# One core, a selective scan and a linear attention: the y and du turns moved into the ring of state banks, the projections spread anew, carries in pairs, the Newton step in PSUM

## The chip, the cores and the metric

The program runs on one core of a Trainium2 chip. The metric is device time in microseconds (us) of one execution; the figure for a kernel is the median of several runs. TensorE, VectorE, ScalarE, GpSimd and SyncE have queues of their own, and each works its queue strictly in the order in which the program issues to it; semaphores are the only tie between them. In the rows below PE is TensorE's matmuls, PEld its weight loads, DVE VectorE, ACT ScalarE, POOL GpSimd and SP SyncE. The profile comes from one further execution under the hardware profiler.

## What is computed

Layer 0 is a Mamba block on 2 images of 4096 tokens and 512 channels; layer 1, which the change does not touch, is a linear attention on its result. Cut to what matters here:

```
h = dA * h + dBu                     # selective scan, per channel d (1024) and state n (16)
y = einsum('bdn,bn->bd', h, c_t)     # sum over the 16 states
...
xn = (xf - mu) * rsqrt(var + EPS) * ln_w + ln_b
xin, z = split(xn @ in_proj_w.T)     # 1024 + 1024 channels
xs = silu(causal_conv4(xin) + conv_b)
dt, Bm, Cm = split(xs @ x_proj_w.T)
delta = softplus(dt @ dt_proj_w.T + dt_proj_b)
y = (selective_scan(xs, delta, -exp(A_log), Bm, Cm) + xs * D_skip) * silu(z)
x = x + y @ out_proj_w.T
```

Inputs and outputs are float32.

## The kernel before

**Tiling.** Layer 0 runs over 16 chunks of 512 tokens. A chunk's 1024 inner channels are 8 tiles (`j`) of 128 partitions, and a tile has 16 states (`n`), so one pass over a chunk has 128 **slots**, `slot = 16*j + n`. In a pass the scan of chunk `c`, the front end of chunk `c+1` (norm, input projection, convolution, x projection) and the output projection of chunk `c-1` run interleaved. `chunk_loop` issues a front end alone, pass 0, a hardware loop over passes 1 to 14, pass 15 and the last projection.

**One slot.** DVE does one `tensor_tensor_scan` (L638) of 512 tokens. Its decay `exp(delta*A)` comes from ACT (L536); its inflow `delta*u*B` comes for 10 of the 16 states (`BY_TENSOR`) from PE, as 4 blocks of a product of the transposed `du_t` with a diagonal matrix (L704, "the inflow" below), for the other 6 (`BY_VECTOR`) from a DVE product (L625). POOL multiplies the state by C (L683), PE adds that into the bank `y_ps` (L815, "the sum"), ACT copies the last column of the state as carry for the next chunk (L516).

**Rings.** PE's inflow, or ACT's decay where DVE made the inflow, goes to one of three PSUM banks `x_ps`, in turn, two slots ahead: what slot `s` issues is for the scan of slot `s+2`, and it waits until the scan of slot `s-1` has freed the bank. States are in a ring of 4 (`hs`), products with C in one of 4 (`hc`).

**Once per tile.** After the last sum ACT copies y (L506, slot n = 2), PE turns it into the bank `pb` (L713, n = 3), DVE adds the skip (L594, n = 4), POOL gates it (L676, n = 5). `pb` also takes the z projection (L787, n = 5 to 8; ACT's tanh L510, n = 9; DVE's product L588, n = 10), the turn of `du = delta*u` (L720, n = 12; POOL makes du at n = 11, ACT copies it to `du_t`, L498, n = 13) and the dt projection (L776, n = 14), which the softplus of the next tile reads (L475 on, n = 0 to 9, POOL at 6, 8, 9).

**Once per pass.** The tables at the file's top give the slot of every projection matmul: `MEAN` and `VARIANCE` (4 each), `OUT_MM` (L804, 4 x 8), `IN_MM` (L757, 8 x 4), `X_MM` (L767, 8); each has 512 columns. After each group of `IN_MM` come ACT's copy and first tap (L448 to L454), three DVE taps (L573), tanh and silu (L461, L579). A Newton step for the reciprocal root (L552 to L560, slot 26) and the scaling (L563, slot 27) are DVE's. Within a slot ACT does all other work first, then the carry, then the decay.

The word "turn" stands for a transpose on PE throughout.

## Time and profile before

| | |
|---|---|
| median of 3 runs | 5342.18 us (5341.98 to 5363.9) |
| profiled execution | 5340.43 us |
| its span, first to last instruction | 5338.7 us |
| granted TensorE clock, mean | 0.973 |
| first scan to last scan of layer 0 | 174.4 to 4546.4 us |
| scan starts of pass 9, pass 10, pass 11 | 2647.0, 2927.1, 3202.9 us |

The profiled execution is 1.75 us under the median, so its rows stand for the runs. Layer 0's passes take most of the span; layer 1 is the last 800 us. Pass 10 (2927.1 to 3202.9 us, 275.8 us) is the one that the rows show by tile; the 15 passes from 174.4 us on, up to the start of the last at 4314.7 us, take 276.0 us each on average. Busy times overlap between engines, so no sum over engines means anything; the question in every stretch is which engine the others wait for.

### The profile page before, as it was taken

How to read it: one execution, taken by the hardware profiler on the slowest of the kernel's cores; microseconds unless marked ns; L12 is line 12 of the kernel's file. 1: busy time of each engine (PE TensorE's matmuls, PEld its weight loads, DVE VectorE, ACT ScalarE, POOL GpSimd, SP SyncE). 2: the span in 40 equal slices, each digit the busy share in tenths (PEclk: the TensorE clock that was granted, in tenths of full speed). 3: DMA queues.
4: the chain of work that ended last, by engine and by line, in shares of the span. 5: the costliest groups of instructions: out<-in, count | busy, mean ns of one | idle time of the engine just before them, and what ended most of it. 6: DMA issues, size and time to landing. Idle time of an engine off the chain costs nothing. (4 is left out here: it accounts for less than half of the span.)

```text
span 5338.7 us, 89822 instructions
## 1 busy us (share of the span) xinstructions
PE 4649.2 (87%) x26392; PEld 3406.2 (64%) x26392; DVE 3953.3 (74%) x4317; ACT 3672.1 (69%) x7235; POOL 3660.5 (69%) x2906
## 2 busy tenths in 40 slices
PE   2798989898989888989898989898898988798998
PEld 0566666666666666666666666666666667586786
DVE  4788878887888898888888888878788888212212
ACT  1677767677777776777777777767676767463563
POOL 1577777787777777777777787777777779332332
PEclk9999999999999999999999999999999999999999
DMA  5102020202020202010101010010102020322313
GB/s 188 52 2 68 2 67 3 65 5 65 5 65 5 61 9 61 9 57 13 57 13 57 13 39 31 28 42 12 58 2 68 1 64 1 111 67 92 113 56 110
DMA packets 119826, 245.63 MB, mean 46 GB/s; under 512 B 10496, under 2 KB 11648, under 8 KB 117728
## 3 DMA queue, kind: packets, MB, share of 16 engines
q1 hardware_dynamic: 110816, 222.30, 12.9%
q10 hardware_dynamic: 8448, 16.78, 0.9%
q8 instruction: 237, 3.88, 0.3%
q14 instruction: 325, 2.66, 0.2%
HBM read 204.44 MB, written 34.60 MB: 45 GB/s over the span
## 5 line engine op out<-in xcount | busy, mean ns | idle before, releaser
L683 POOL TENSOR_TENSOR hc<-hs,c_rows 128x512 f32<-128x512 f32 x2048 | 2626.2, 1299 | 996.9 <-DVE hs L638 930.9
L638 DVE TENSOR_TENSOR_SCAN hs<-da,carry,bank 128x512 f32<-128x512 f32 x1280 | 1623.0, 1268 | 133.0 <-PE bank L704 52.8
L704 PE MATMUL bank<-b_diag,du_t 128*128 128x128 f32 x10240 | 1414.1, 282 | 290.0 <-DVE hs L638 258.3
L815 PEld LDWEIGHTS bank<-identity,hc 128*128 128x128 f32 x8192 | 1010.6, 142 | 825.3 <-issue 720.2
L704 PEld LDWEIGHTS bank<-b_diag,du_t 128*128 128x128 f32 x10240 | 1269.4, 195 | 364.4 <-DVE hs L638 350.2
L815 PE MATMUL bank<-identity,hc 128*128 128x128 f32 x8192 | 1232.3, 276 | 58.7 <-ACT sp_l L506 39.4
L638 DVE TENSOR_TENSOR_SCAN hs<-bank,carry,hs 128x512 f32<-128x512 f32 x768 | 963.3, 1263 | 43.3 <-ACT bank L536 43.3
L536 ACT ACTIVATE da<-delta,neg_a 128x512 f32<-128x512 f32 x1280 | 910.7, 711 | 21.4 <-DVE hs L638 19.9
L516 ACT ACTIVATE carry<-hs,keep_now 128x1 f32<-128x1 f32 x2032 | 582.6, 287 | 327.1 <-DVE hs L638 320.9
L986 POOL TENSOR_TENSOR xg_low<-xg,xg_high 128x512 fp32r<-128x512 f32 x192 | 248.7, 1296 | 474.1 <-ACT xg_high L1010 466.6
L804 PE MATMUL bank<-xs,w_out 128*128 (+1 forms) x1024 | 520.5, 622 | 35.9 <-issue 34.3
L757 PE MATMUL bank<-xn,w_in 128*128 (+1 forms) x1024 | 524.8, 604 | 18.6 <-ACT xn L441 10.8
L625 DVE TENSOR_TENSOR hs<-bank,b_rows 128x512 f32<-128x512 f32 x768 | 518.2, 675 | 13.1 <-ACT carry L516 7.3
L787 PE MATMUL bank<-xn,w_in 128*128 (+1 forms) x1024 | 525.2, 595 | 0.0
L536 ACT ACTIVATE bank<-delta,neg_a 128x512 f32<-128x512 f32 x768 | 521.4, 679 | 0.5
L573 DVE SCALAR_TENSOR_TENSOR bank<-raw,w_conv,bank 128x512 f32<-128x512 f32 x384 | 288.4, 751 | 43.2 <-ACT bank L454 34.0
L804 PEld LDWEIGHTS bank<-xs,w_out 128*128 128x128 f32 x1024 | 180.7, 199 | 148.6 <-issue 143.5
L594 DVE SCALAR_TENSOR_TENSOR xs<-xs,skip,bank 128x512 f32 (+1 forms) x128 | 95.2, 744 | 220.8 <-PE bank L713 220.7
L651 POOL TENSOR_TENSOR sp_w<-sp_w,sp_e 128x512 f32<-128x512 f32 x128 | 163.4, 1276 | 136.0 <-ACT sp_w L490 136.0
L1010 ACT ACTIVATE xg<-xl,gn_bias,gn_scale 128x512 f32<-128x512 f32 x192 | 154.9, 807 | 138.3 <-DMA xl<-x 126.4
L510 ACT ACTIVATE zs<-bank 128x512 f32<-128x512 f32 x128 | 76.5, 597 | 233.9 <-PE bank L787 233.9
L1099 DVE COPY ek_t<-l_bank 128x512 f32<-128x512 f32 x64 | 44.3, 692 | 219.1 <-PE l_bank L1174 219.1
(157 smaller groups left out, 5987.8 us busy)
## 6 DMA issues: line engine op xcount, KB each, us to landing
c_rows<-b_and_c_rows SPq DMA_DIRECT2D x256, 256.0 KB, 3.4
xl<-x SPq DMA_DIRECT2D x48, 1024.0 KB, 5.6
b_rows<-b_and_c_rows SPq DMA_DIRECT2D x96, 256.0 KB, 3.7
c_rows<-in_x SPq DMA_DIRECT2D x8, 2048.0 KB, 8.5
xn<-in_x ACTq DMA_DIRECT2D x16, 1024.0 KB, 7.6
xres<-in_x SPq DMA_DIRECT2D x64, 256.0 KB, 2.9
x<-xres SPq DMA_DIRECT2D x64, 256.0 KB, 2.0
out<-keys SPq DMA_DIRECT2D x16, 1024.0 KB, 5.0
```

Of the source, the lines that this page charges most:

```text
L516: act.activation(carry[:, col:col + 1], hs[:, (n - 1) % H_RING, T - 1:T], ACT.Copy, scale=keep_now[:, 0:1]).then_inc(carried, 1)
L536: act.activation(x_ps[x][:, :] if nn in BY_VECTOR else da[:, x, :], delta[:, jn % 2, :], ACT.Exp, scale=neg_a[:, jn, nn:nn + 1]).then_inc( ...
L573: dve.scalar_tensor_tensor(in_ps[t % 2][:, :], raw[:, TAPS - 1 - s:TAPS - 1 - s + T], w, in_ps[t % 2][:, :], ALU.mult, ALU.add).then_inc(c ...
L625: dve.tensor_tensor(hs[:, nn % H_RING, :], du_ps[:, :], b_rows[:, v, :], ALU.mult).then_inc(dbu_ready, 1)
L638: dve.tensor_tensor_scan(hs[:, n % H_RING, :], decay, inflow, carry[:, STATE * j + n:STATE * j + n + 1], ALU.mult, ALU.add).then_inc(h_rea ...
L683: pool.tensor_tensor(hc[:, n % HC_RING, :], hs[:, n % H_RING, :], c_rows[:, n, :], ALU.mult).then_inc(hc_ready, 1)
L704: mm = pe.matmul(x_ps[target % STEPS % X_RING][:, q * P:(q + 1) * P], du_t[:, q * P:(q + 1) * P], b_diag[:, w, q, :], start=True, stop=True)
L757: mm = pe.matmul(in_ps[t % 2][:, :], w_in[:, ct, t * P:(t + 1) * P], xn[:, f % 2, ct, :], start=ct == 0, stop=ct == CT - 1)
L787: mm = pe.matmul(pb[:, :], w_in[:, ct, lo:lo + P], xn[:, c % 2, ct, :], start=ct == 0, stop=ct == CT - 1)
L804: mm = pe.matmul(out_ps[ct][:, :], w_out[:, k, ct * P:(ct + 1) * P], xs[:, o % 2, k, :], start=k == 0, stop=k == JT - 1)
L815: mm = pe.matmul(y_ps[:, q * P:(q + 1) * P], hc[:, ns % HC_RING, q * P:(q + 1) * P], identity[:, :], start=ns == 0 and q == 0, stop=ns == ...
L986: pool.tensor_tensor(xg_parts[1][:, u, ct, :], xg[:, ct % 2, :], xg_parts[0][:, u, ct, :], ALU.subtract).then_inc(lowered, 1)
```

## The change

Seven things, all in layer 0:

1. The turns of y and du leave `pb` and take places in the ring of three banks: `ring_bank` counts y after state 5 and du after state 13, so that a tile has 18 places. For the two states behind each of them (6, 7 and 14, 15) the bank comes free one scan later (`scans_before`). `du_t` gets two buffers.
2. Per-tile slots: y's copy 2 to 3, its turn 3 to 4, skip 4 to 6, gate 5 to 7; z's matmuls 5-8 to 2, 3, 6, 9, its product 10 to 12; du 11 to 10; softplus pieces by one or two slots.
3. `OUT_MM`, `IN_MM`, `X_MM` are spread otherwise; all four groups of `OUT_MM` use `pout`, `IN_MM` takes `in_ps = (pa, pa, pout, pa, pout, pa, pout, pa)`, `X_MM` takes `pout`.
4. Within a slot ACT does the carry and the decay first; carries are copied two columns at a time, every second slot.
5. `SUM_LAG` 2 to 3: PE adds a state three slots after its scan.
6. The Newton step works in the PSUM bank `pa`, and the second buffer of the squares is `raw`.
7. `out_last` counts the last output group's matmuls one by one, so that `xs` is freed tile by tile.

PE's order about the turn of y, tile 6 of pass 0 (L713 there, L718 now, is the turn; `hc` rows are sums, `b_diag` rows inflows, `w_x` and `w_in` rows projections), before:

```order
238 L704 MATMUL bank<-b_diag,du_t 128x128 x4
239 L767 MATMUL bank<-xs,w_x 128x512 x2
240 L815 MATMUL bank<-identity,hc 128x128 x4
241 L713 MATMUL bank<-identity,sp_l 128x128 x4
242 L767 MATMUL bank<-xs,w_x 128x512 x2
243 L815 MATMUL bank<-identity,hc 128x128 x4
244 L704 MATMUL bank<-b_diag,du_t 128x128 x4
```

and now:

```order
248 L742 MATMUL bank<-b_diag,du_t 128x128 x4
249 L790 MATMUL bank<-xs,w_x 128x512
250 L814 MATMUL bank<-xn,w_in 128x512
251 L846 MATMUL bank<-identity,hc 128x128 x4
252 L790 MATMUL bank<-xs,w_x 128x512
253 L814 MATMUL bank<-xn,w_in 128x512
254 L846 MATMUL bank<-identity,hc 128x128 x4
255 L718 MATMUL bank<-identity,sp_l 128x128 x4
256 L742 MATMUL bank<-b_diag,du_t 128x128 x4
```

The turn has moved from the head of slot 3 to the head of slot 4, straight ahead of the inflow for state 6, and two z matmuls stand ahead of it.

DVE's order about the skip, tile 4 of pass 0 (L638 and L659 are scans, L625 and L647 the DVE inflow, L594 and L609 the skip), before:

```order
148 L638 SCALAR_TENSOR_TENSOR hs<-bank,carry,hs 128x512
149 L638 SCALAR_TENSOR_TENSOR hs<-da,carry,bank 128x512
150 L594 SCALAR_TENSOR_TENSOR xs<-xs,skip,bank 128x512
151 L625 TENSOR_TENSOR hs<-bank,b_rows 128x512
152 L638 SCALAR_TENSOR_TENSOR hs<-da,carry,bank 128x512
```

and now:

```order
147 L647 TENSOR_TENSOR hs<-bank,b_rows 128x512
148 L659 SCALAR_TENSOR_TENSOR hs<-da,carry,bank 128x512
149 L594 SCALAR_TENSOR_TENSOR xs<-xs,bank 128x512
150 L659 SCALAR_TENSOR_TENSOR hs<-bank,carry,hs 128x512
151 L609 SCALAR_TENSOR_TENSOR xs<-xs,skip,bank 128x512
152 L659 SCALAR_TENSOR_TENSOR hs<-da,carry,bank 128x512
```

Two scans (states 4 and 5) that stood behind the skip now stand ahead of it.

ACT's order in slots 2 and 3 of the same tile (L516 and L424 are carries, L536 and L444 decays, L506 and L548 the copy of y, L461 and L503 a tanh), before:

```order
287 L483 ACTIVATE sp_e<-sp_e 128x512
288 L506 ACTIVATE sp_l<-bank 128x512
289 L516 ACTIVATE carry<-hs,keep_now 128x1
290 L536 ACTIVATE da<-delta,neg_a 128x512
291 L486 ACTIVATE sp_w<-sp_e,units 128x512
```

and now:

```order
248 L424 ACTIVATE carry<-hs,keep_now 128x2
249 L444 ACTIVATE da<-delta,neg_a 128x512
250 L528 ACTIVATE sp_w<-sp_e,units 128x512
251 L444 ACTIVATE bank<-delta,neg_a 128x512
252 L503 ACTIVATE xs<-bank 128x512
253 L532 ACTIVATE sp_w<-sp_w,units 128x512
254 L548 ACTIVATE sp_l<-bank 128x512
```

The decays for states 4 and 5 now stand ahead of the copy of y, which before was ahead of both, and one carry of two columns stands for two.

The diff, cut to its core (renamed bank operands, buffer shapes and the removed twins of moved code are left out):

```diff
-SUM_LAG = 2
+SUM_LAG = 3
...
-NORM, MEAN, CENTER = (4, 5, 9, 10), (6, 7, 10, 11), 15
-SQUARE, VARIANCE = (17, 20), (17, 18, 20, 21)
-RSTD, NEWTON, SCALE, AFFINE = 24, 26, 27, 29
-OUT_MM = ((0, 0, 1, 2, 3, 3, 9, 9), (12, 12, 13, 13, 14, 16, 16, 18), (25, 25, 26, 27, 28, 28, 29, 29),
-          (30, 32, 32, 33, 34, 35, 35, 36))
-OUT_ADD = (11, 20, 31, 38)
-IN_MM = ((41, 42, 43, 44), (48, 49, 50, 51), (52, 57, 57, 58), (60, 61, 62, 63), (67, 68, 73, 73), (75, 76, 77, 78),
-         (82, 83, 84, 89), (91, 92, 93, 94))
-TAP3, CONV, TANH, SILU = 1, 3, 5, 7
-X_MM, DBL, DT_SPLIT, B_TURN = (98, 99, 100, 102), 104, 105, 107
-DT_MM, SP_ABS, SP_EXP, SP_ROUND, SP_LN, SP_REST, SP_SUM, SP_DELTA = 14, 0, 2, 4, 5, 6, 8, 9
-DU, DU_TURN, DU_T, DU_COPY = 11, 12, 13, 15
-Z_MM, Z_TANH, Z_SILU = (5, 6, 7, 8), 9, 10
-Y_COPY, Y_BACK, Y_SKIP, Y_GATE = 2, 3, 4, 5
+Y_AFTER, DU_AFTER = 5, 13
+Y_BANK, DU_BANK = (Y_AFTER + 1) % X_RING, (DU_AFTER + 2) % X_RING
...
+def ring_bank(n):
+    return (n + (n > Y_AFTER) + (n > DU_AFTER)) % X_RING
...
+def scans_before(n):
+    return 2 if Y_AFTER < n <= Y_AFTER + 2 or n > DU_AFTER else 3
...
+NORM, MEAN, CENTER = (3, 4, 6, 7), (6, 8, 11, 12), 15
+SQUARE, VARIANCE = (17, 20), (18, 19, 21, 22)
+RSTD, NEWTON, SCALE, AFFINE = 24, 26, 27, 28
+OUT_MM = ((0, 0, 1, 3, 5, 6, 9, 10), (13, 16, 16, 18, 19, 21, 23, 24), (28, 29, 29, 32, 32, 35, 35, 38),
+          (42, 44, 45, 48, 48, 51, 51, 54))
+OUT_ADD = (12, 27, 41, 57)
+IN_MM = ((39, 41, 42, 44), (53, 54, 55, 57), (59, 60, 61, 62), (65, 66, 67, 68), (70, 71, 73, 74), (76, 77, 78, 80),
+         (82, 83, 84, 86), (88, 89, 90, 92))
+TAP3, CONV, TANH, SILU = 2, 4, 5, 7
+X_MM, DBL, DT_SPLIT, B_TURN = (94, 95, 96, 96, 97, 98, 99, 100), 102, 104, 105
+DT_MM, SP_ABS, SP_EXP, SP_ROUND, SP_LN, SP_REST, SP_SUM, SP_DELTA = 14, 0, 1, 3, 6, 4, 8, 9
+DU, DU_TURN, DU_T, DU_COPY = 10, DU_AFTER - 1, DU_AFTER, 15
+Z_MM, Z_TANH, Z_SILU = (2, 3, 6, 9), 10, 12
+Y_COPY, Y_BACK, Y_SKIP, Y_GATE = 3, Y_AFTER - 1, Y_AFTER + 1, 7
...
+            in_ps = (pa, pa, pout, pa, pout, pa, pout, pa)
+            bc_rows = sq[3 * RANK:, :]
+            squares = (sq[:, :], raw[:, 0:T])
...
+                            if scan and n % 2 == 0 and slot > 0:
+                                col = slot - 2
+                                act.wait_ge(h_ready, step)
+                                act.activation(carry[:, col:col + 2], hs[:, col % H_RING:col % H_RING + 2, T - 1],
+                                               ACT.Copy, scale=keep_now[:, 0:1]).then_inc(carried, 1)
...
+                            target = slot + 2
+                            if scan if target < STEPS else front:
+                                jn, nn = target // STATE % JT, target % STATE
+                                if nn == 0:
+                                    act.wait_ge(delta_ready, tile + 2)
+                                wait(act, h_ready, step + (3 - scans_before(nn) if nn in BY_VECTOR else 0) if scan else 0)
+                                if nn == Y_AFTER + 3 and nn in BY_VECTOR:
+                                    wait(act, y_skip, tile)
+                                act.activation(x_ps[ring_bank(nn)][:, :] if nn in BY_VECTOR else da[:, nn % X_RING, :],
+                                               delta[:, jn % 2, :], ACT.Exp,
+                                               scale=neg_a[:, jn, nn:nn + 1]).then_inc(da_ready, 1)
...
-                                    wait(act, out_mm, CT * c)
+                                    if project:
+                                        act.wait_ge(out_last, JT * (c - 1) + t + 1)
...
+                                    wait(act, dbu_mm, N_T * (nt - 1))
+                                    act.activation(du_t[:, jn % 2, :], x_ps[DU_BANK][:, :], ACT.Copy).then_inc(du_t_ready, 1)
...
-                                act.wait_ge(h_ready, prev + 1)
-                                act.activation(carry[:, col:col + 1], hs[:, (n - 1) % H_RING, T - 1:T], ACT.Copy,
-                                               scale=keep_now[:, 0:1]).then_inc(carried, 1)
...
-                                dve.tensor_tensor(sq[:, 1, :], sq[:, 0, :], sq[:, 0, :], ALU.mult).then_inc(newton, 1)
+                                dve.scalar_tensor_tensor(pa[:, :], pa[:, :], LN_EPS, sq[:, :], ALU.add,
+                                                         ALU.mult).then_inc(newton, 1)
                                 dve.wait_ge(newton, 4 * f + 1)
-                                dve.scalar_tensor_tensor(sq[:, 1, :], pa[:, :], LN_EPS, sq[:, 1, :], ALU.add,
-                                                         ALU.mult).then_inc(newton, 1)
+                                dve.tensor_tensor(pa[:, :], pa[:, :], sq[:, :], ALU.mult).then_inc(newton, 1)
                                 dve.wait_ge(newton, 4 * f + 2)
...
                                 dve.tensor_tensor(xn[:, f % 2, :, :], xn[:, f % 2, :, :],
-                                                  sq[:, 0:1, :].broadcast_to([P, CT, T]),
+                                                  pa[:, :].unsqueeze(1).broadcast_to([P, CT, T]),
                                                   ALU.mult).then_inc(scaled, 1)
...
+                            if n == Y_BACK and ((scan and j > 0) or (project and j == 0)):
+                                pe.wait_ge(y_copied, tile)
+                                if scan:
+                                    pe.wait_ge(h_ready, step)
+                                for q in range(BLOCKS):
+                                    mm = pe.transpose(x_ps[Y_BANK][:, q * P:(q + 1) * P],
+                                                      sp_l[:, q * P:(q + 1) * P], identity[:, :])
+                                mm.then_inc(y_back, 1)
+                            if n == DU_TURN and (front if j == 7 else scan):
+                                pe.wait_ge(du_ready, tile + 2)
+                                wait(pe, h_ready, step if scan else 0)
+                                for q in range(BLOCKS):
+                                    mm = pe.transpose(x_ps[DU_BANK][:, q * P:(q + 1) * P], du[:, q * P:(q + 1) * P],
+                                                      identity[:, :])
+                                mm.then_inc(du_turned, 1)
...
-                                wait(pe, h_ready, step + (target % STEPS < X_RING - 1))
+                                wait(pe, h_ready, step + 3 - scans_before(nn) if scan else 0)
+                                if nn == Y_AFTER + 3:
+                                    wait(pe, y_skip, tile)
                                 for q in range(BLOCKS):
-                                    mm = pe.matmul(x_ps[target % STEPS % X_RING][:, q * P:(q + 1) * P],
-                                                   du_t[:, q * P:(q + 1) * P], b_diag[:, w, q, :], start=True, stop=True)
+                                    mm = pe.matmul(x_ps[ring_bank(nn)][:, q * P:(q + 1) * P],
+                                                   du_t[:, jn % 2, q * P:(q + 1) * P], b_diag[:, w, q, :], start=True, stop=True)
                                 mm.then_inc(dbu_mm, 1)
...
-                            if n == Y_BACK and ((scan and j > 0) or (project and j == 0)):
-                                pe.wait_ge(y_copied, tile)
-                                if front if j == 7 else scan:
-                                    pe.wait_ge(dt_read, tile + 2)
...
-                            if n == DU_TURN and (front if j == 7 else scan):
-                                pe.wait_ge(du_ready, tile + 2)
-                                wait(pe, zs_ready, tile + 1 if scan else 0)
...
+                                    if ct == 0 and t == 0:
                                         pe.wait_ge(xn_ready, CT * (f + 1))
-                                        wait(pe, x2_ready, CT * (c - 1) + 4 - t)
-                                        if not project:
...
+                                    if ct == 0 and t == 2 and project:
+                                        pe.wait_ge(x2_ready, CT * c)
+                                    if ct == 0 and t == 1:
+                                        pe.wait_ge(xs_ready, JT * f + 1)
+                                    if ct == 0 and t > 2:
                                         pe.wait_ge(xs_ready, JT * f + t - 1)
...
                             if n == DT_MM and (scan if j < 6 else front):
-                                wait(pe, du_t_ready, tile + 2 if scan or j == 7 else 0)
+                                if scan:
+                                    pe.wait_ge(zs_ready, tile + 1)
...
                                     if k == 0 and ct > 0:
-                                        pe.wait_ge(x2_ready, CT * o + min(ct, 2))
-                                    if k == 0 and ct == 3 and front:
-                                        pe.wait_ge(newton, 4 * f + 2)
+                                        pe.wait_ge(x2_ready, CT * o + ct)
...
-                            if (scan and slot >= SUM_LAG) or (project and slot < SUM_LAG):
-                                js, ns = (slot - SUM_LAG) // STATE % JT, (slot - SUM_LAG) % STATE
-                                pe.wait_ge(hc_ready, step - SUM_LAG + 1)
+                            js, ns = (j, n - SUM_LAG) if n >= SUM_LAG else (j - 1, n - SUM_LAG + STATE)
+                            if scan if js >= 0 else project:
+                                done = STATE * (JT * c + js) + ns
+                                pe.wait_ge(hc_ready, done + 1)
```

## Rows read from the trace of the kernel before

**Rows 1.** Busy time and share of the span, the profile's first part.
```profile
PE 4649.2 (87%) x26392; PEld 3406.2 (64%) x26392; DVE 3953.3 (74%) x4317; ACT 3672.1 (69%) x7235; POOL 3660.5 (69%) x2906
```
**Rows 2.** Pass 10, tiles 0 to 7: stretch, length, busy us by engine, PEclk.
```profile
2927.10:2966.10 39.00, 35.46 (x184) 23.49 (x183) 27.80 (x28) 25.82 (x51) 25.03 (x20) 0.96 0.25 78
2966.10:3006.80 40.70, 35.57 (x201) 24.56 (x200) 33.10 (x34) 30.76 (x57) 29.12 (x21) 1.00 0.04 14
3006.80:3039.50 32.70, 31.04 (x193) 22.93 (x193) 27.56 (x30) 22.52 (x47) 26.00 (x21) 1.00 0.05 17
3039.50:3071.10 31.60, 30.02 (x177) 21.14 (x176) 29.45 (x33) 26.05 (x55) 25.91 (x21) 1.00 0.00 1
3071.10:3103.40 32.30, 29.17 (x186) 21.85 (x185) 30.10 (x34) 25.55 (x55) 26.70 (x23) 1.00 0.00 1
3103.40:3135.50 32.10, 28.36 (x180) 21.05 (x179) 29.36 (x33) 25.76 (x55) 26.15 (x22) 1.00 0.00 1
3135.50:3171.30 35.80, 31.68 (x189) 22.99 (x187) 27.96 (x31) 25.75 (x53) 25.76 (x22) 0.95 0.01 3
3171.30:3202.90 31.60, 23.12 (x154) 18.72 (x154) 29.24 (x34) 21.59 (x43) 27.35 (x23) 0.96 0.53 158
```
**Rows 3.** Waits: who, for whom, us in total, times, longest.
```profile
PE bank L704 <- DVE hs L638: 258.3, 228, 5.5
...
DVE xs L594 <- PE bank L713: 220.7, 109, 3.9
...
DVE zs L588 <- ACT zs L510: 147.4, 98, 2.4
```
**Rows 4.** Timeline of PE in pass 10, without idle: start, length, line.
```profile
3043.13 1.06 PE L704 MATMUL bank<-b_diag,du_t 128*128 128x128 f32 x8
3044.02 1.02 PE L757 MATMUL bank<-xn,w_in 128*128 x2
3044.88 0.60 PE L815 MATMUL bank<-identity,hc 128*128 128x128 f32 x4
3045.32 0.60 PE L713 MATMUL bank<-identity,sp_l 128*128 128x128 f32 x4
```
**Rows 5.** Timeline of DVE in pass 10, the same stretch.
```profile
3046.74 0.68 DVE L625 TENSOR_TENSOR hs<-bank,b_rows 128x512 f32<-128x512 f32 x1
3047.34 1.27 DVE L638 TENSOR_TENSOR_SCAN hs<-da,carry,bank 128x512 f32<-128x512 f32 x1
3048.53 1.26 DVE L638 TENSOR_TENSOR_SCAN hs<-bank,carry,hs 128x512 f32<-128x512 f32 x1
3049.70 2.31 DVE L573 SCALAR_TENSOR_TENSOR bank<-raw,w_conv,bank 128x512 f32<-128x512 f32 x3
```
**Rows 6.** Timeline of PE at the start of pass 10.
```profile
2930.85 3.56 PE L804 MATMUL bank<-xs,w_out 128*128 x4 [3.54 <-issue]
...
2939.50 1.88 PE L804 MATMUL bank<-xs,w_out 128*128 x4
```
**Rows 7.** Timeline of ACT at the start of pass 10.
```profile
2930.88 0.69 ACT L475 ACTIVATE sp_e<-bank,b_dt 128x512 f32<-128x512 f32 x1 [4.71 <-issue]
```
**Rows 8.** Groups by line, 100 to 4430 us: count, busy us, mean ns, idle.
```profile
L516 ACT ACTIVATE carry<-hs,keep_now 128x1 f32<-128x1 f32 x1962 | 562.5, 287 | 315.3 <-DVE hs L638 309.1
...
L494 ACT ACT_TABLE_LOAD x125 | 160.4, 1283 | 2.2
...
L560 DVE TENSOR_TENSOR sq<-sq 128x512 f32<-128x512 f32 x16 | 24.4, 1524 | 0.6
L552 DVE TENSOR_TENSOR sq<-sq 128x512 f32<-128x512 f32 x16 | 21.4, 1341 | 24.3 <-ACT sq L434 24.3
...
L554 DVE SCALAR_TENSOR_TENSOR sq<-bank,sq 128x512 f32<-128x512 f32 x16 | 11.1, 692 | 0.6
```
**Rows 9.** Timeline of the front end alone, PE's input projections of two groups.
```profile
121.97 3.70 PE L757 MATMUL bank<-xn,w_in 128*128 128x512 f32 x8 [2.24 <-DVE xs L579]
...
126.72 3.70 PE L757 MATMUL bank<-xn,w_in 128*128 128x512 f32 x8 [1.05 <-DVE xs L579]
```

More of the change, by code:

```diff
@@ L635, in vector_chunk @@
                                     wait(dve, hc_ready, step + 1 - H_RING)
-                                    wait(dve, carried, step + 1 - H_RING)
-                                    decay, inflow = da[:, x, :], x_ps[x][:, :]
+                                    wait(dve, carried, pairs_done(-H_RING))
+                                    decay, inflow = da[:, n % X_RING, :], x_ps[ring_bank(n)][:, :]
                                 dve.tensor_tensor_scan(hs[:, n % H_RING, :], decay, inflow,
@@ L784, in tensor_chunk @@
                                         pe.wait_ge(dt_read, tile + 2)
-                                    wait(pe, y_skip, tile)
+                                    else:
+                                        pe.wait_ge(zs_ready, tile)
                                 lo = INNER + j * P
```

134 lines of the change are left out of this document (58 added, 76 removed).

## Prediction

> **What bounds the kernel now.** I read the shares of busy time first [rows 1]: PE 87%, DVE 74%, ACT and POOL 69% each, so PE is nearest to full, but no engine is. Then one pass by tiles [rows 2]. In tiles 0 to 3 PE is busy 35.46 of 39.00, 35.57 of 40.70, 31.04 of 32.70 and 30.02 of 31.60 us. In tiles 4 and 5 PE and DVE are level, 28 to 30 of 32 us. Tile 6 takes 35.80 us though neither has more work than in tile 5 (the granted clock is 0.95 there). In tile 7 DVE has 29.24 of 31.60 us, PE only 23.12. Over the pass PE is busy 244 and DVE 235 of 275.8 us (sums of the rows). The third view says why they don't fill it [rows 3]: PE waits 258.3 us for scans, DVE 220.7 us for the turn of y and 147.4 us for z's tanh. Two engines of nearly equal load stand in turn, each behind the other's in-order queue. So the bound is the larger of the two in each tile, plus what is lost in handing over.
>
> **Unit costs.** From start to start, PE takes 0.89 us for an inflow, 0.86 for a 512-column matmul and 0.44 for a sum; a turn is as long as a sum [rows 4]. DVE takes 0.60 for its inflow, 1.18 for a scan, some 2.2 for the three taps (2.31 with the overlap) [rows 5]. A tile's fixed work on PE is 10 inflows, 16 sums, 4 z matmuls, 2 turns and a dt projection (0.3, my estimate from the sum's row): 8.9 + 7.0 + 3.4 + 0.9 + 0.3 = 20.6 us. Tile 3 adds 12 projection matmuls: 30.9 counted, 30.02 measured in 31.60 [rows 2], so a tile full of PE work runs about 0.8 us over its count. DVE's fixed work is 16 scans, 6 inflows, skip and z: 18.9 + 3.6 + 1.3 = 23.8 us.
>
> **The change part by part.**
>
> *The spread.* Counted from the tables, the projection matmuls of tiles 0 to 7 were 17, 16, 11, 12, 8, 8, 8, 0 and are 13, 14, 12, 13, 11, 11, 6, 0; 80 either way. At 0.86 each PE now has 31.8, 32.6, 30.9, 31.8, 30.1, 30.1, 25.8 and 20.6 us. Nothing is saved in sum. What moves out of tiles 0, 1 and 6 goes to tiles 4 and 5, where DVE is the longer one.
>
> *y.* The DVE wait for the turn is 220.7 us in 109 waits, 2.02 each [rows 3]. Turn and skip now have two slots between them, so a scan and an inflow more as cover, 1.18 + 0.60 [rows 5]. I take the wait as gone but for 0.25 us. Next is the inflow for state 6: it stands behind the turn, and its bank is now free only after scan 4. From then DVE has scan 5 and the skip, some 1.85 us, PE 0.89: 0.95 to spare. What is queued behind PE's new wait at slot 4 is that inflow, a projection and a sum, and DVE's scan 6 waits for them. The copy that it waits for takes about 0.7 us (an ACT instruction of that shape took 0.69 [rows 7]); from the last sum in slot 2 PE has z, a projection and a sum to do, 0.86 + 0.86 + 0.44, so it is hidden; in a slot 3 without a projection the cover is 1.3.
>
> *z.* 147.4 us in 98 waits, 1.5 each [rows 3]. Three slots now lie between the last matmul and the product where two did, 1.2 to 1.8 us more. Gone.
>
> *The Newton step.* Two products of two SBUF operands took 1341 and 1524 ns, the one with a PSUM operand 692 [rows 8]. At 692 the step is 1.5 us shorter a pass; the bounds are no gain and 1.5. I take 1.5, by the nearest row, and it counts only in tile 1. The Trainium skill, "VectorE: DVE Perf Modes", section "The TRN2 errata", charges a PSUM source 62 cycles more than an SBUF one, which would be 0.19 us more for the three operations that gain one (an estimate from that table), against this part; the rows here say the opposite. The Trainium skill's "GPSIMD Engine Reference", section "1. Specifications", names contention of GpSimd with VectorE instructions that read two SBUF inputs, and these two rows fit that.
>
> *Carries in pairs.* 562.5 us of ACT's time [rows 8] are nearly halved. ACT is 69% busy [rows 1], so I cost it at nothing; the cover is that DVE needs a carry only three slots later.
>
> *The logarithm.* It costs ACT two table loads of 1.28 us a tile [rows 8], now in slots 6 and 7, ahead of the decay for state 9. From the skip on, with 0.69 for each pass over a tile [rows 7]: decay 0.7, load and logarithm 2.0, load and decay 2.0, so 4.7, against DVE's two scans, an inflow and another scan, 4.1: 0.6 us may be lost in a tile that DVE bounds. In tile 4 the first tap of the convolution lands in the same slot, two such passes and two short copies, an estimated 1.8 us more: 2.4 at most, and I take 1.8.
>
> *The edge of the loop.* PE stands 3.54 us [rows 6], ACT 4.71 [rows 7], and the four matmul halves after it take 3.56 against 1.88 us later [rows 6]: the 1.2 GHz level after the idle stretch, 2.4 GHz after. Both stay: 3.5 + 1.7 us in tile 0.
>
> *Tile 1.* Newton (4 x 0.69), scaling (four times 0.60, as long as four inflows) and now the second output's add with its statistics (2 x 0.6) fall into slots 26 and 27 of DVE. Adding unit costs slot by slot from slot 16, PE has done slots 16 to 27 after 25.8 us and DVE ends scan 27 after 29.0: du's turn in slot 28 waits 3.2 us, and all of PE's queue behind it.
>
> *Nothing either way:* du one slot earlier, `du_t` twice, `out_last`, the sum's lag. The lag makes POOL wait for the sum four states back one slot longer; POOL has 26 of 32 us [rows 2], which covers it; else 0.44 us a slot.
>
> *Ends.* In the front end alone groups 0 and 1 share a bank, so one more step of 4.75 us stands in line [rows 9], and the last output group waits for an add: +5.5 us in all, once.
>
> **Sum.** Tile 0: 31.8 + 3.5 + 1.7 = 37.0. Tile 1: 32.6 + 0.8 + 3.2 = 36.6. Tile 2: 30.9 + 0.8 = 31.7. Tile 3: 32.6. Tile 4 by DVE: 23.8 + three taps 6.6 + three silus 1.8 = 32.2, + 1.8 = 34.0. Tile 5: 30.1 on PE, 30.0 on DVE, + 1.2 = 31.3. Tile 6 by DVE: 23.8 + 2.2 + 0.6 + 0.6 = 27.2, + 0.8 = 28.0. Tile 7 keeps its 31.6 [rows 2]. That is 262.8 us against 275.8, 13.0 a pass; mainly tile 6 (7.8), tile 1 (4.1) and tile 0 (2.0), while tile 4 loses 1.7. Over 14 loop passes, and half for each of passes 0 and 15, which lack one side's work: 15 x 13.0 = 195. The profiled execution took 5340.43 us: 5340.4 - 195 + 5.5 = 5151; it lies 1.75 under the median, so **5153 us**.
>
> **The rivals.**
>
> *Packed.* The handing over costs nothing: each tile takes the larger count, 37.0, 32.6, 30.9, 31.8, 32.2, 30.1, 27.2, 31.6 = 253.4, 22.4 a pass, 15 x 22.4 - 5.5 = 330 less: 5012 us. For it: waits that exceed a slot vanish with one slot more. Against: PE lacks a slot of freedom at four states a tile.
>
> *Slower: the wait of y moves to PE.* At slot 4 PE would wait 2.02 us, what DVE waits now [rows 3], if ACT came late with the copy, which now stands behind the decays for states 4 and 5; scan 6 then waits a further 0.89. That is 2.9 a tile against 1.6 gained (13.0 / 8), over 120 tiles 156 us, so 5500. It decides from 1.6 us a tile. Against it: the cover of 2.2 us above.
>
> *No change.* The waits only change places: PE's 258.3 us for scans [rows 3] grow by what DVE no longer waits, at the inflows for states 6 and 7 and du's turn, 1.6 us a tile: 5340 or so.
>
> *A weaker gain.* Half of that: 5260 to 5315.
>
> **How the numbers follow.** Forecast (5080 to 5260) 0.47; packed (under 5080) 0.22; weaker 0.10; no change 0.10; slower 0.11. Faster by over 0.5% (27 us, about what a measurement of this kernel tells from no change) is 0.79, within 0.10, slower 0.11. The range is 4985 (packed, 27 us on) to 5320, which leaves out the slower case, most of no change.
>
> **What would show it.** Tile 6 at 28 and tile 1 under 38 us; DVE's waits for the turn of y and z's tanh under 40 us each; PE's wait at slot 28 near 3 us; the Newton step's four operations all near 0.7 us; tile 7 unchanged. Wrong if PE's new first wait is for ACT's copy, or tiles 2 and 3 grow by more than 1.5 us.

## The result, and the profile after

The changed kernel takes **5274.06 us** (5267.98 to 5285.28), the kernel before, timed beside it, 5342.08: a ratio of 0.9869 with a 95% interval of 0.9842 to 0.9896. The prediction said 5153, in a range of 4985 to 5320. Sign and range held; the gain is 68 us where 189 were forecast.

The page of the kernel after begins with the shares of busy time (engine, busy us, share of the span of 5272.2 us, instructions), to set beside [rows 1]:

```profile
PE 4649.4 (88%) x26392; PEld 3440.3 (65%) x26392; DVE 3947.5 (75%) x4317; ACT 3497.5 (66%) x6211; POOL 3635.1 (69%) x2906
```

ACT has 1024 instructions fewer, from the paired carries, and 175 us less to do; the rest of the work is nearly what it was. So the question is where the waits went. The windows of pass 10, tiles 0 to 7, answer to [rows 2] (stretch, length, busy us of PE, PEld, DVE, ACT and POOL, granted clock, DMA share, GB/s):

```profile
2895.70:2933.80 38.10, 35.30 (x196) 24.36 (x195) 27.86 (x28) 23.42 (x41) 25.91 (x21) 0.96 0.24 77
2933.80:2971.50 37.70, 31.10 (x173) 21.34 (x172) 30.29 (x33) 27.22 (x46) 26.35 (x21) 1.00 0.04 15
2971.50:3004.50 33.00, 33.00 (x204) 24.60 (x203) 27.70 (x29) 24.83 (x47) 27.59 (x22) 1.00 0.02 9
3004.50:3035.90 31.40, 29.87 (x172) 20.95 (x171) 28.99 (x33) 21.56 (x40) 25.03 (x20) 1.00 0.03 10
3035.90:3068.80 32.90, 31.79 (x197) 23.57 (x196) 31.59 (x36) 26.17 (x51) 25.91 (x21) 1.00 0.00 1
3068.80:3104.10 35.30, 31.36 (x181) 22.49 (x180) 32.38 (x38) 28.13 (x55) 26.77 (x23) 0.95 0.01 1
3104.10:3136.70 32.60, 28.18 (x174) 21.43 (x173) 26.31 (x28) 21.76 (x40) 25.92 (x21) 0.96 0.01 3
3136.70:3168.90 32.20, 25.68 (x173) 21.23 (x172) 29.28 (x35) 19.76 (x34) 26.80 (x22) 0.94 0.53 159
```

Tiles 1 and 6 got shorter (40.70 to 37.70, 35.80 to 32.60), tile 5 longer (32.10 to 35.30), and tiles 5 to 7 now show a granted clock of 0.94 to 0.96. Taken as means over the 14 passes of the loop, between the first scans of the tiles (this is the measure for all tiles from here on):

| tile | 0 | 1 | 2 | 3 | 4 | 5 | 6 | 7 | pass |
|---|---|---|---|---|---|---|---|---|---|
| before | 38.65 | 41.74 | 32.70 | 31.60 | 32.76 | 32.55 | 35.83 | 31.13 | 276.96 |
| forecast | 37.0 | 36.6 | 31.7 | 32.6 | 34.0 | 31.3 | 28.0 | 31.6 | 262.8 |
| after | 37.88 | 38.04 | 33.03 | 31.38 | 32.94 | 35.25 | 31.82 | 32.07 | 272.39 |

Tiles 5 and 6 hold 7.8 us of the 9.6 by which the pass misses its forecast. Outside the passes the ends are near a draw: the first scan starts 11.6 us later (186.0 against 174.4 us; 5.5 forecast for all ends), the last pass is 8.3 us shorter.

The waits after (who, for whom, us in total, times, longest) stand beside [rows 3]:

```profile
PE bank L742 <- ACT du_t L540: 183.9, 101, 3.1
PE bank L742 <- DVE hs L659: 95.6, 124, 4.3
...
ACT bank L444 <- DVE hs L659: 443.0, 228, 4.5
...
POOL hc L704 <- PE bank L846: 434.4, 466, 3.1
...
DVE xs L609 <- PE bank L718: 143.5, 77, 5.0
...
DVE zs L603 <- ACT zs L552: 4.9, 15, 0.3
```

L742 is the inflow, L540 ACT's copy of the turned du, L444 the decay, L704 POOL's product with C, L846 the sum, L609 the skip, L603 z's product, L659 the scan. PE's wait for scans fell as hoped and z's wait is gone, but two waits are new: PE for the copy of du (25.4 us before), POOL for the sum (53.6 before).

The first can be followed in the last quarter of tile 5. ACT, from the timeline (start, length, line, out<-in, idle before):

```profile
3095.65 0.70 ACT L444 ACTIVATE bank<-delta,neg_a 128x512 f32<-128x512 f32 x1 [1.47 <-DVE hs L659]
3098.02 0.69 ACT L444 ACTIVATE bank<-delta,neg_a 128x512 f32<-128x512 f32 x1 [1.67 <-DVE hs L659]
3098.65 0.58 ACT L540 ACTIVATE du_t<-bank 128x512 f32<-128x512 f32 x1
```

and PE at the same time:

```profile
3094.32 0.60 PE L725 MATMUL bank<-identity,du 128*128 128x128 f32 x4
...
3095.62 1.04 PE L846 MATMUL bank<-identity,hc 128*128 128x128 f32 x8
3099.35 1.66 PE L742 MATMUL bank<-b_diag,du_t 128*128 128x128 f32 x8 [2.69 <-ACT du_t L540]
```

The turn of du is done before 3095. Its copy could start there, but it stands in ACT's queue behind the decays for states 14 and 15. With du in the ring, these may only be written once scans 12 and 13 have freed their banks, one scan later than other decays, so ACT stands for 1.47 and 1.67 us, the copy starts at 3098.65, and PE idles 2.69. What follows on PE is dearer too, as two windows around the idle time show (columns as above):

```profile
3095.00:3099.35 4.35, 1.66 (x10) 0.94 (x9) 4.35 (x6) 2.03 (x5) 3.20 (x3) 1.00 0.01 2
3099.35:3104.00 4.65, 4.65 (x20) 3.41 (x21) 3.69 (x5) 4.58 (x11) 1.43 (x2) 0.63 0.00 0
```

After a stretch in which PE was busy 1.66 of 4.35 us the granted clock is 0.63 on average, that is for the most part the 1.2 GHz level, and the eight blocks of two inflows take 1.66 us. The clock's rows at that level that begin in layer 0's passes sum to 270 us, against 205 before.

### The profile page after: what moved, and what is told of

It is laid out like the page before. It is cut to its first block and busy times, and to the rows that moved or that the text cites. A ratio compares the mean times of both kernels' runs of the same rounds, so it can differ in the third digit from the quotient of the medians.

```text
span 5272.2 us, 90572 instructions
## 1 busy us (share of the span) xinstructions
PE 4649.4 (88%) x26392; PEld 3440.3 (65%) x26392; DVE 3947.5 (75%) x4317; ACT 3497.5 (66%) x6211; POOL 3635.1 (69%) x2906
## 3 DMA queue, kind: packets, MB, share of 16 engines
q8 instruction: 237, 3.88, 0.3%
## 5 line engine op out<-in xcount | busy, mean ns | idle before, releaser
L704 POOL TENSOR_TENSOR hc<-hs,c_rows 128x512 f32<-128x512 f32 x2048 | 2598.1, 1278 | 931.9 <-DVE hs L659 456.7
L659 DVE TENSOR_TENSOR_SCAN hs<-da,carry,bank 128x512 f32<-128x512 f32 x1280 | 1630.9, 1274 | 213.7 <-PE bank L742 110.4
L742 PE MATMUL bank<-b_diag,du_t 128*128 128x128 f32 x10240 | 1425.2, 284 | 282.3 <-ACT du_t L540 183.9
L742 PEld LDWEIGHTS bank<-b_diag,du_t 128*128 128x128 f32 x10240 | 1287.6, 197 | 347.4 <-issue 178.2
L846 PEld LDWEIGHTS bank<-identity,hc 128*128 128x128 f32 x8192 | 1016.9, 144 | 664.4 <-issue 558.3
L846 PE MATMUL bank<-identity,hc 128*128 128x128 f32 x8192 | 1251.3, 277 | 17.0 <-ACT sp_l L548 12.3
L444 ACT ACTIVATE da<-delta,neg_a 128x512 f32<-128x512 f32 x1280 | 906.1, 716 | 192.0 <-DVE hs L659 190.4
L659 DVE TENSOR_TENSOR_SCAN hs<-bank,carry,hs 128x512 f32<-128x512 f32 x768 | 962.3, 1266 | 0.5
L444 ACT ACTIVATE bank<-delta,neg_a 128x512 f32<-128x512 f32 x768 | 526.3, 685 | 555.0 <-DVE hs L659 443.0
L647 DVE TENSOR_TENSOR hs<-bank,b_rows 128x512 f32<-128x512 f32 x768 | 518.3, 675 | 73.2 <-POOL hc L704 56.1
L832 PE MATMUL bank<-xs,w_out 128*128 (+1 forms) x1024 | 534.7, 626 | 29.9 <-issue 27.6
L424 ACT ACTIVATE carry<-hs,keep_now 128x2 f32<-128x2 f32 x1008 | 292.6, 290 | 241.5 <-DVE hs L659 238.7
L814 PEld LDWEIGHTS bank<-xn,w_in 128*128 128x128 f32 x1024 | 174.6, 191 | 123.0 <-issue 122.4
L609 DVE SCALAR_TENSOR_TENSOR xs<-xs,skip,bank 128x512 f32 (+1 forms) x128 | 94.5, 739 | 143.5 <-PE bank L718 143.5
```

The source lines that it names most:

```text
L424: act.activation(carry[:, col:col + 2], hs[:, col % H_RING:col % H_RING + 2, T - 1], ACT.Copy, scale=keep_now[:, 0:1]).then_inc(carried, 1)
L444: act.activation(x_ps[ring_bank(nn)][:, :] if nn in BY_VECTOR else da[:, nn % X_RING, :], delta[:, jn % 2, :], ACT.Exp, scale=neg_a[:, jn, ...
L647: dve.tensor_tensor(hs[:, nn % H_RING, :], du_ps[:, :], b_rows[:, v, :], ALU.mult).then_inc(dbu_ready, 1)
L659: dve.tensor_tensor_scan(hs[:, n % H_RING, :], decay, inflow, carry[:, STATE * j + n:STATE * j + n + 1], ALU.mult, ALU.add).then_inc(h_rea ...
L704: pool.tensor_tensor(hc[:, n % HC_RING, :], hs[:, n % H_RING, :], c_rows[:, n, :], ALU.mult).then_inc(hc_ready, 1)
L742: mm = pe.matmul(x_ps[ring_bank(nn)][:, q * P:(q + 1) * P], du_t[:, jn % 2, q * P:(q + 1) * P], b_diag[:, w, q, :], start=True, stop=True)
```

## The experiments

Three theories stood at the start. **A**: the copy of du is late by ACT's order. **B**: the sum that lags by three states, with products in a ring of four, makes POOL stand, and du and the inflows with it. **C**: the end of the front end, spread into tiles 5 and 6, costs there. All times are medians, all ratios are against the kernel before, timed beside the run.

| run | us | ratio, 95% interval | loop pass |
|---|---|---|---|
| changed kernel | 5274.06 | 0.9869 [0.9842, 0.9896] | 272.39 |
| e1_du_t_slot13 | 5211.43 | 0.9768 [0.9742, 0.9795] | 268.71 |
| e2_du_t_slot12 | 5280.32 | 0.9892 [0.9865, 0.992] | 273.04 |
| s2_sum_lag_2 | 5228.02 | 0.9806 [0.978, 0.9832] | 268.37 |
| c1_old_tail | 5224.02 | 0.9794 [0.9768, 0.9819] | 268.62 |
| b1_three_together | 5141.94 | 0.9627 [0.9611, 0.9643] | 263.93 |
| b2_free_inflow | 5142.29 | 0.9626 [0.961, 0.9642] | 264.42 |
| b3_second_add_later | 5159.44 | 0.9659 [0.9643, 0.9675] | 265.02 |
| n1_newton_sbuf | 5302.26 | measured once | 274.54 |
| z1_old_z_slots | 5300.07 | 0.992 [0.9892, 0.9949] | 274.06 |
| h1_old_output_slots | 5196.92 | 0.9716 [0.9685, 0.9746] | 267.54 |
| k1_single_carries | 5168.66 | 0.9667 [0.9639, 0.9695] | 265.90 |
| l1_log_one_slot_earlier | 5124.91 | 0.9589 [0.956, 0.9618] | 262.64 |

**ACT's copy of du ahead of one decay.** The copy moves from the end of ACT's slot 13 to its head:

```diff
@@ scalar_chunk, head of the slot
+if n == DU_T and (front if j == 7 else scan):
+    act.wait_ge(du_turned, tile + 2)
+    wait(act, dbu_mm, N_T * tile)
+    act.activation(du_t[:, (j + 1) % JT % 2, :], x_ps[DU_BANK][:, :], ACT.Copy).then_inc(du_t_ready, 1)
 if scan and n % 2 == 0 and slot > 0:
```

> The changed kernel (5274 us), in which ACT copies the turned du ahead of the decay for state 15 instead of behind it. Theory A (PE stands for that copy, 11.1 us a pass, because it is queued behind decays that wait for scans 12 and 13): the inflow for state 0 still waits for scan 13, so only 1.3 of the 2.7 us of a stall comes back, in four tiles of eight: some 5 us a pass, 15 x 5 = 75, so 5200; PE's wait for the copy falls from 183.9 us to under 60, its wait for scans rises. Theory B (POOL, which waits 434 us for the sums since they lag by three states, is what makes du and the inflows late): within 15 us of 5274. Theory C (the end of the front end, laid into tiles 5 and 6, is what costs): within 15 us of 5274.

Measured: 63 us less, 3.7 a pass. Its waits of PE, and the window of tile 6 in pass 10:

```profile
PE bank L742 <- DVE hs L659: 215.3, 258, 4.2
...
PE bank L742 <- ACT du_t L424: 5.8, 16, 0.8
```

```profile
3062.96:3092.63 29.67, 26.55 (x178) 20.64 (x177) 26.10 (x28) 21.61 (x39) 25.20 (x21) 1.00 0.01 4
```

The copy (L424 now) is waited for 5.8 us in place of 183.9, and a part of that has become a wait for scans, as A said. Tile 6 falls from 31.82 to 29.66 with the clock at 1.00; rows at 1.2 GHz that begin in tile 6 fall from 82 to 7 us, in all passes from 270 to 174. So A holds, as one of several causes, and the low clock of tile 6 went with these stalls.

**The copy another slot earlier.** `n == DU_T` becomes `n == DU_TURN`, and the inflow loses a wait:

```diff
-wait(pe, h_ready, step + 3 - scans_before(nn) if scan else 0)
+if nn > 0:
+    wait(pe, h_ready, step + 3 - scans_before(nn) if scan else 0)
```

> The changed kernel, in which ACT copies the turned du ahead of the decay for state 14 as well, one slot earlier, and PE's inflow for state 0 waits for that copy alone and no longer for scan 13. Theory A: PE's wait for the copy goes (under 30 us), 10 us a pass come back, 15 x 10 = 150, so 5125; if the half-speed clock of tiles 5, 6 and 7 (154 us of rows at 1.2 GHz in the loop) follows from these stalls, up to 77 us more, so 5050; tile 6 at 28 to 29.5 instead of 31.8, tile 5 at 33. Theories B and C: within 20 us of 5274.

Measured: 5280, no gain; this expectation of A failed. The waits of ACT and of DVE say why:

```profile
ACT du_t L424 <- PE bank L725: 414.0, 128, 5.3
...
DVE hs L647 <- ACT carry L428: 139.5, 86, 3.5
```

Now ACT stands at the head of slot 12 for the turn, 414 us, with a carry and the decay for state 14 queued behind; DVE waits 139.5 us for that carry ahead of its inflow. In ACT's queue the copy has one good place, after what must not be late and before what waits longer.

**Sums that lag by two again.**

```diff
-SUM_LAG = 3
+SUM_LAG = 2
-Y_COPY, Y_BACK, Y_SKIP, Y_GATE = 3, Y_AFTER - 1, Y_AFTER + 1, 7
+Y_COPY, Y_BACK, Y_SKIP, Y_GATE = 2, Y_AFTER - 1, Y_AFTER + 1, 7
```

> The changed kernel with sums that lag by two states again, and with them the copy of y in slot 2 instead of 3. Theory B: POOL's wait for the sums (434 us) falls under 80 and du and the vector inflows come earlier, 4 us a pass or more, so 5215 or less. Theory A: PE's wait for the copy of du stays near 180 us and the time within 20 us of 5274, or above it, since PE has one slot less between a product of POOL's and its sum.

Measured: 46 us less, 4.0 a pass. POOL's wait, and tile 6 of pass 10:

```profile
POOL hc L704 <- PE bank L846: 42.9, 49, 3.2
```

```profile
3068.28:3097.40 29.12, 26.18 (x171) 19.84 (x170) 26.10 (x28) 21.32 (x39) 25.22 (x21) 1.00 0.01 4
```

Of 434.4 us 42.9 are left. Tile 0 loses 2.1 us and tile 6 1.8 in the mean; in tile 6 PE's wait for POOL's du falls from 1.70 to 0.42 us a pass, and its wait for the copy of du from 2.60 to 1.43. B holds as well, for tiles 0 and 6. The copy of y moved with the lag, so the 46 us are those of both; no run moved one alone.

**The old end of the table.**

```diff
-IN_MM = (..., (70, 71, 73, 74), (76, 77, 78, 80), (82, 83, 84, 86), (88, 89, 90, 92))
+IN_MM = (..., (69, 70, 73, 73), (75, 76, 77, 78), (82, 83, 84, 89), (91, 92, 93, 94))
-X_MM, DBL, DT_SPLIT, B_TURN = (94, 95, 96, 96, 97, 98, 99, 100), 102, 104, 105
+X_MM, DBL, DT_SPLIT, B_TURN = (98, 98, 99, 99, 100, 100, 101, 102), 104, 105, 107
```

The slots are those of the kernel before, but for the first group's start and the spacing of the x matmuls.

> The changed kernel with the end of its table as it was in the kernel before: projections of groups 4 to 7 in slots 69 to 94, the eight x matmuls in slots 98 to 102, and the three steps behind them in 104, 105 and 107. Theory C (the spread put too much into tiles 5 and 6): tiles 5 and 6 together fall from 67.1 us to 63 or 64, 15 x 3.5 = 52, so 5220. Theory A: PE's wait for the copy of du stays between 130 and 200 us, tile 6 goes back to 34 to 36 us as it was before and tile 5 to 32 or 33, no gain: 5270 to 5310. Theory B: no difference, within 15 us of 5274.

Measured: 50 us less. Tiles 5 and 6 of pass 10:

```profile
3032.79:3063.39 30.60, 28.01 (x178) 21.07 (x177) 29.35 (x34) 24.53 (x47) 26.15 (x21) 1.00 0.01 2
3063.39:3096.40 33.01, 29.41 (x190) 22.43 (x189) 28.16 (x31) 24.20 (x46) 26.24 (x22) 1.00 0.01 3
```

DVE's work in tile 5 falls from 32.38 to 29.35 us (34 instructions for 38) and the tile with it, to 30.6; tile 6 takes 33.4 in the mean. Together they are 3.0 us shorter. C holds too, though PE's wait for the copy of du stays at 182.7 us. Each theory had denied the other two, and all three were right about a third each.

**The three together.** 

> The three edits of before that each took 45 to 65 us off the changed kernel, together: the turned du copied ahead of the decay for state 15, sums that lag by two states with y copied in slot 2, and the old end of the table. If they cost in three separate places (additive theory): 5274 - 63 - 46 - 50 = 5115, passes of 261 us, tile 0 at 35.8, tile 5 at 30.5, tile 6 at 30 to 31. If each only gave back the same loss of PE (one shared theory, the waits and the low clock of tiles 5 to 7): 5190 to 5215.

Measured: 5141.94 us, faster than both kernels. Tiles 5 and 6 of pass 10:

```profile
2980.80:3011.14 30.34, 28.55 (x179) 21.11 (x179) 29.25 (x33) 24.66 (x47) 26.17 (x22) 1.00 0.00 1
3011.14:3041.79 30.65, 29.74 (x189) 22.34 (x189) 27.88 (x32) 24.13 (x44) 26.13 (x22) 1.00 0.01 3
```

Of the 159 us of the single runs 132 come back together; by the ratios to the kernel before, which was timed beside each run, 2.4% of 2.4%; by the passes, 8.5 of 11.5 us. So the costs are separate, or overlap by a quarter at most. What the passes show of an overlap lies in tiles 0 and 6, some 1 us each.

**Is the wait dropped in the second run to blame?** 

> The three edits together, and PE's inflow for state 0 waits for the copy of du alone, no longer for scan 13. If ACT's order alone made the copy late (theory A): PE's wait for scans at the inflow for state 0 (4.65 us a pass in the run with the copy in slot 13) goes or turns into a shorter wait for the copy, 1 to 3 us a pass, so 15 to 45 us under the three together. If it was the missing wait that made the run with the copy in slot 12 slow: as slow as that, 5 us or more a pass over the three together. Rival (that run was slow since ACT stood 25.8 us a pass for the turn of du, with the decay for state 14 behind it): no loss here, since the copy is in slot 13.

The inflow's edit of the second run, on top of the three. Measured: 5142.29, no difference. So the missing wait does no harm with the copy in slot 13, and what is left to explain the copy in slot 12 is ACT's queue, as its waits above say. The 15 to 45 us that theory A promised did not come either: PE's stands at that inflow (0.2 to 0.7 us in tiles 3 to 7) go, but PE stands longer a few inflows on, at the start of the next tile (0.91 us in tiles 5 and 6, where it was 0.26).

**The second output's add later.**

```diff
-OUT_MM = (..., (28, 29, 29, 32, 32, 35, 35, 38), ...)
-OUT_ADD = (12, 27, 41, 57)
+OUT_MM = (..., (31, 31, 32, 32, 34, 35, 35, 38), ...)
+OUT_ADD = (12, 30, 41, 57)
```

> The three edits together, and the add of the second output group moved from slot 27 to slot 30, with the third group's matmuls from slot 31 on instead of 28. If the turn of du in slot 28 waits because Newton's step, the scaling and this add fall on VectorE together (the prediction's term for tile 1): the add and its statistics, 1.2 us, leave the stretch ahead of slot 28, PE's wait there falls from 3.22 to 2.0 us, tile 1 gets 1.2 us shorter or more where the low clock of slots 27 to 30 goes too, so 15 x 1.2 = 18 us, up to 45. Rival: the later matmuls of group 3 stand in PE's way in tile 2, and tile 2 gives back what tile 1 gains: within 8 us of the three together.

Measured: 17 us more than the three together. The waits of PE:

```profile
PE bank L725 <- DVE hs L659: 25.6, 15, 1.8
PE bank L742 <- ACT du_t L424: 25.2, 16, 1.8
```

The wait in slot 28 falls from 3.2 to 1.8 us, so the prediction's account of this wait is right (1.2 us were to go, 1.4 went). All of it turns up again one step on, at the copy of du (25.2 us, against 1.5 with the three together), and tile 2 grows by 1.6 us while tile 1 falls by 0.8: the rival.

**The Newton step in SBUF again.** The four operations of the changed kernel write and read `squares[1]`, which is in SBUF, where they had used the bank `pa`.

> The changed kernel with the Newton step and the scaling in SBUF again. If the operand in PSUM is what made the two products short (prediction: 1.5 us a pass): they take 1300 to 1550 ns again instead of 700, PE's wait in slot 28 grows from 3.22 to 4.6 us and tile 1 from 38.04 to 39.4, some 20 us in all. If it was the place of the step in the program: the products stay at 700 ns, tile 1 as it is.

Measured: 5302.26 us, tile 1 at 40.01 instead of 38.04. The groups by line, with their mean ns (one of the 16 is that of the front end alone):

```profile
L575 DVE TENSOR_TENSOR raw<-raw,sq 128x512 f32<-128x512 f32 x16 | 24.2, 1515 | 0.6
L572 DVE TENSOR_SCALAR raw<-raw 128x512 f32<-128x512 f32 x16 | 21.1, 1320 | 0.5
L570 DVE TENSOR_TENSOR raw<-raw,sq 128x512 f32<-128x512 f32 x16 | 18.7, 1172 | 0.5
```

In the changed kernel the second reads as below, and the other two take 699 ns:

```profile
L570 DVE TENSOR_TENSOR bank<-bank,sq 128x512 f32<-128x512 f32 x16 | 11.2, 700 | 0.6
```

The bank is what makes the step short: it is 1.9 us longer without it, and tile 1 grows by as much (2.0 us). PE's wait in slot 28 did not grow to 4.6 us, as was expected; it fell (30.8 us in all, from 45.6), and PE stands at the inflow of slot 27 instead, 3.88 us a pass where it was 1.80.

**z in its old slots**, on the three together: `Z_MM, Z_TANH, Z_SILU = (5, 6, 7, 8), 9, 10` for `(2, 3, 6, 9), 10, 12`.

> The three edits together (5142 us), with z as it was in the kernel before: its four matmuls in slots 5 to 8, the tanh in 9, the product in 10. If the wait that the change took from VectorE was worth something (the prediction's z term): some 9 us a pass of waits for the tanh come back, and the part of them in tiles 4 to 7, 5.5 us by the trace of before, lengthens these tiles: 15 x 5.5 = 82, so 5225. If the waits only change places: within 15 us of 5142.

Measured: 158 us more, twice what was expected. DVE's wait:

```profile
DVE zs L603 <- ACT zs L552: 252.2, 113, 3.3
```

The wait comes back larger than it was in the kernel before (252.2 us against 147.4), and tiles 3 to 6 grow by 2.0 to 2.3 us each (tile 3 from 31.69 to 33.88). Of the parts put back here z's slots are the dearest. But the 158 us are not what they earned over the kernel before: here the old slots stand in ACT's new order, with the decay ahead of the tanh, and the wait is larger for it or for another part of the change; no run separates these.

**The old slots of the output**, on the three together: `OUT_MM` and `OUT_ADD` as before, but for the fourth group, which shares the bank now, waits for the third add and goes to slots 32 to 36, and the first input group in 41 to 44.

> The three edits together, with the first part of the table as it was before: output matmuls of the four groups in slots 0 to 9, 12 to 18, 25 to 29 and 32 to 36, adds in 11, 20, 31 and 38, the first projection in 41 to 44. Counts of projection matmuls in tiles 0 to 3 are 17, 16, 12 and 8 instead of 13, 14, 13 and 12. By the prediction's count of PE's work: tile 0 4 x 0.86 = 3.4 us longer, tile 1 1.7 longer, less 1.2 since the second add leaves the crowded stretch, tile 2 0.9 and tile 3 0.5 to 1 shorter: 2.4 a pass, 15 x 2.4 = 36, so 5175. Rival (the spread of the outputs only moves the loss, as the spread of the end did): within 15 us of 5142 or faster.

Measured: 55 us more, 3.6 a pass. The counts expected were off: the tables give 17, 15, 12 and 8 projection matmuls in tiles 0 to 3, against 13, 14, 12 and 13. The sum has the sign that was expected, the places are others: tile 0 +0.7 (3.4 expected), tile 1 +1.5, tile 2 +2.7 with as many matmuls as without the edit, tile 3 -1.3 with five fewer. It looks as if a queue that is too full in tiles 0 and 1 is paid for in tile 2, but no run shows that path.

**Single carries**, on the three together:

```diff
-if scan and n % 2 == 0 and slot > 0:
-    col = slot - 2
+if scan and slot > 0:
+    col = slot - 1
```

> The three edits together, with one carry copied per state instead of two at once, 290 us more of ScalarE's time. Prediction (carries cost nothing, VectorE needs one only three slots later): within 15 us of 5142. Rival (ScalarE's order is what others stand behind, as the copy of du showed): 0.14 us more in each slot lands on decays and copies, a quarter of the 290 us shows, 5200 or more.

Measured: 27 us more, with the ends of the two intervals just touching, and 2.0 us a pass in the traces. So, as far as these runs tell, the pairs are worth a tenth of the ACT time that they save, not nothing; the 5200 of the rival did not come.

**The logarithm one slot earlier**, on the three together: `SP_LN` 5 for 6.

> The three edits together, with the logarithm (and its two loads of a table) in slot 5 instead of 6, ahead of the decay for state 8 and of that decay's wait for the skip. The prediction put the cost of slot 6 at 0.6 us in each tile that VectorE bounds and 1.8 in tile 4, 3 to 4 us a pass: then 15 x 3 = 45 us come back, 5097, or part of it, 5110 to 5125. Rival one (ScalarE was hidden there): within 15 us of 5142. Rival two (the logarithm now stands for the turn of y, with the decay for state 8 queued behind it): slower by 2 us a pass, 5170.

Measured: 5124.91 us, the fastest of all; 17 us under the three together, though the intervals overlap. DVE's wait for the Newton step's guess:

```profile
DVE bank L567 <- ACT sq L479: 12.6, 16, 7.5
```

With the three together this wait is 35.9 us. The gain is not where the prediction put it: tile 1 falls by 2.0 us, as the guess comes earlier (DVE waits 0.24 us a pass for it there, not 1.85, and PE 0.18 us at the inflow of slot 27, not 1.79). Tile 4 rises by 1.0: the logarithm now stands ahead of the copies for the first tap, for which DVE waits 1.42 us there, and had not waited. The other tiles move by 0.3 at most.

## Why the prediction was right in its direction and wrong in its size

**Three steps failed:** the crossing of du and the sums' lag, both put at "nothing either way", and the spread's end, counted too small. Each is taken up below.

**That the sum came true without them is in part luck.** With these three undone (b1_three_together) a pass is 13.0 us shorter than before (263.93 against 276.96), the sum's 13.0, and the time is 5142 where 5153 was forecast. But the old end of the table is not the kernel that the sum was for, and by tiles the misses cancel: tile 6 is 2.6 us over its forecast and tile 1 1.4, tiles 3, 4 and 5 are 0.9, 1.4 and 1.0 under. What held part by part: z's wait went to 4.9 us; Newton's operations all take 0.70 us; PE waits 3.22 us at du's turn in slot 28 where 3.2 was forecast, though that was not all that PE waits there. In pass 10 of the changed kernel:

```profile
2959.82 1.16 PE L742 MATMUL bank<-b_diag,du_t 128*128 128x128 f32 x8 [1.80 <-DVE hs L659]
2960.82 0.60 PE L846 MATMUL bank<-identity,hc 128*128 128x128 f32 x4
2964.63 0.66 PE L725 MATMUL bank<-identity,du 128*128 128x128 f32 x4 [3.22 <-DVE hs L659]
```

**"Nothing either way: du one slot earlier, du_t twice" failed** (63 us). For y the prediction asked what the ring's later bank pins and who is queued behind that. For du, the second crossing of the same ring, it did not ask. The decays for states 14 and 15 are pinned by a scan more, and the copy that PE needs stood behind them. Its own sign of error, PE's new first wait for a copy of ACT's, came true for this copy (tile 7, said to stay, grew by 0.9 with it, and was back within 0.3 without it). The rival "y's wait moves to PE" was the right mechanism at the wrong crossing.

**"The sum's lag: POOL has 26 of 32 us, which covers it" failed** (46 us). A busy share was no cover for the ring: with a lag of three in a ring of four, POOL may be one product ahead of PE, and a longer delay of PE stops it. The fallback of 0.44 us a slot would have been far too much; the 434 us of waits cost about a tenth of themselves.

**The spread's end failed in size** (50 us). The prediction said that work moves to tiles 4 and 5, where DVE is the longer one, but counted two groups of taps for tile 5. The third group falls in slot 96 ahead of that slot's scan, so it lengthens tile 5: DVE's count there is 32.2, not 30.0, and 32.38 was measured. In the old place the tile takes 30.3 to 30.6.

**Tile 1** was 1.4 us short, by a wait that the sum has no term for. PE stands 5.0 us there, not 3.2: ahead of the turn in slot 28 it stands 1.80 us at the inflow of slot 27, whose scan is behind the Newton step, and the step itself waits for ACT's guess of the root:

```profile
2955.09 0.70 DVE L567 SCALAR_TENSOR_TENSOR bank<-bank,sq 128x512 f32<-128x512 f32 x1 [1.86 <-ACT sq L475]
```

With the logarithm one slot earlier both waits all but go and the tile falls by 2.0 us. Rows at 1.2 GHz that begin in tile 1 sum to 68 us after, 41 before, and the prediction charged that level at the loop's edge alone; what they add is not shown.

**Tile 4's logarithm** was charged 1.8 us and cost 0.4. DVE does wait for the decay for state 9 (the scan at 3054.46), but the cover left out the three taps, which in tile 4 stand in the same stretch: with their 2.2 us it is 6.3 against 6.5, a wait of 0.2.

```profile
3050.56 2.32 DVE L588 SCALAR_TENSOR_TENSOR bank<-raw,w_conv,bank 128x512 f32<-128x512 f32 x3
3052.79 1.28 DVE L659 TENSOR_TENSOR_SCAN hs<-bank,carry,hs 128x512 f32<-128x512 f32 x1
3054.46 1.28 DVE L659 TENSOR_TENSOR_SCAN hs<-da,carry,bank 128x512 f32<-128x512 f32 x1 [0.40 <-ACT carry L424]
```

The profile names ACT's carry there, but by the program scan 9 needs only carries of slot 6 and before; of what it waits for, the decay, done at 3054.24, comes last. Tile 2 was 1.3 us over its forecast and tile 3 1.2 under; together they fit it.

**y's wait** fell to 143.5 us, not to 0.25 a tile. What is left lies in tiles 0 to 2, where PE is the longer one, and in tile 6, from which it goes with the three edits (106.4 us are left then); so it probably costs little (no run moved it alone), but not for the prediction's reason, the slot more. **Carries** one by one cost 27 us, not nothing.

What stays open: by how much the low clock, apart from the idle time before it, lengthens a pass, and whether tile 6 would come to its 28.0 with the new table kept and the other two costs gone. No run here changed the one without the other, or made those two edits alone together.

## What to carry to other kernels

When a bank joins a ring, list for each crossing which writes are now pinned by one step more, and then who stands behind them in the writer's queue, above all small copies that another engine needs at once. A busy share does not show that a wait is covered: with a ring of four and a consumer that lags by three, a producer at 69% waited 434 us. And count a tile's work by the instruction that ends it, because an item at the boundary moved a forecast by 2 us here.
